# Two batches of the attention normalised and projected inside the last sequences of the first stage

**Trace summary.** How to read it: one execution, slowest core, us unless ns; L and a number is a source line. 1 busy time by engine, 2 the same in 40 slices (tenths; PEclk the granted TensorE clock), 3 DMA queues, 4 the chain that set the end, 5 groups by cost and what they waited for, 6 DMA issues and landing times. The chain is left out here.

```text
span 2145.9 us, 48278 instructions
## 1 busy us (share of the span) xinstructions
PE 2053.0 (96%) x16392; PEld 1747.2 (81%) x16392; DVE 1354.7 (63%) x2815; ACT 1116.7 (52%) x2216; POOL 963.6 (45%) x1062
## 2 busy tenths in 40 slices
PE   6999968999999999999997999999999999999997
PEld 6999965666666666657997999999988888888886
DVE  6888844677667667675645776788745454545452
ACT  6777743666666666655662333344345454545452
POOL 0000001355555556555744444444255656565653
PEclk9999986999999999999997999999999999999998
DMA  7766721123233333217984444454245454545442
GB/s 253 271 255 252 259 79 32 44 91 100 81 105 109 96 96 98 87 62 234 315 267 137 152 151 142 144 180 151 82 121 118 90 117 90 117 90 115 92 84 30
DMA packets 134519, 289.09 MB, mean 135 GB/s; under 512 B 23009, under 2 KB 64738, under 8 KB 128098
## 3 DMA queue, kind: packets, MB, share of 16 engines
q1 hardware_dynamic: 84322, 176.99, 25.0%
q0 software_dynamic: 50048, 110.14, 20.2%
HBM read 186.90 MB, written 95.42 MB: 132 GB/s over the span
## 5 line engine op out<-in xcount | busy, mean ns | idle before, releaser
L1057 DVE TENSOR_REDUCE neg_max<-ring 128x2 f32<-128x512 f32 (+1 forms) x384 | 250.5, 683 | 99.4 <-PE ring L1558 97.6
L828 POOL TENSOR_SCALAR_AFFINE_SELECT weights_diag<-weights_diag 128x512 f32<-128x512 f32 x256 | 158.4, 643 | 269.6 <-ACT weights_diag L940 269.4
L2753 POOL DMA_INDIRECT out<-eo,row_put x128 | 201.2, 1572 | 161.5 <-ACT eo L2817 136.5
L2891 DVE TENSOR_TENSOR ex_hid<-ex_up_ps,gelu 128x512 f32<-128x512 f32 x128 | 87.0, 689 | 172.0 <-ACT gelu L2801 172.0
L2801 ACT ACTIVATE gelu<-ex_gate_ps 128x512 f32<-128x512 f32 x128 | 76.3, 596 | 186.8 <-PE ex_up_ps L62 186.8
L2223 POOL DMA_INDIRECT picked_rows<-results,lo_row_now x128 | 133.4, 1042 | 56.0 <-issue 29.5
L940 ACT ACTIVATE weights_diag<-ring 128x512 f32<-128x512 f32 x256 | 138.5, 599 | 23.6 <-PE ring L1574 23.6
L60 PE MATMUL ex_down_ps<-ex_dn_lo,ex_hid_hi 128*128 128x256 f32 x512 | 145.0, 283 | 2.8 <-issue 2.8
L61 PE MATMUL ex_down_ps<-ex_dn_hi,ex_hid_lo 128*128 128x256 f32 x512 | 145.4, 284 | 0.0
L62 PE MATMUL ex_down_ps<-ex_dn_hi,ex_hid_hi 128*128 128x256 f32 x512 | 144.9, 283 | 0.0
L315 POOL DMA_DIRECT2D c<-c_sb x31 | 17.0, 549 | 279.8 <-DVE c_sb L381 279.8
(11 more groups left out here) (397 smaller groups left out, 7528.4 us busy)
## 6 DMA issues: line engine op xcount, KB each, us to landing
ug_raw<-in_w_ug SPq DMA_DIRECT2D x32, 1028.0 KB, 5.1
dn_raw<-in_w_dn SPq DMA_DIRECT2D x32, 640.0 KB, 5.2
q_t<-sorted_rows SPq DMA_DIRECT2D x136, 128.0 KB, 3.3
moe_w<-in_expert_gu SPq DMA_DIRECT2D x16, 1024.0 KB, 4.9
results<-c0n POOLq DMA_DIRECT2D x33, 256.0 KB
x_raw<-in_x_t SPq DMA_DIRECT2D x32, 256.0 KB, 5.1
c0n<-c SPq DMA_DIRECT2D x32, 256.0 KB, 4.3
c0r<-c SPq DMA_DIRECT2D x32, 256.0 KB
```

The source lines that it names most:

```text
L828: nc.gpsimd.affine_select(part, part, [[0, G], [1, P]], ALU.is_ge, 0.0, base=0, channel_multiplier=-1).then_inc(kept_done, 1)
L1057: nc.vector.tensor_reduce(out, src, AX_X, ALU.max, negate=True).then_inc(max_done, 1)
L2753: nc.gpsimd.indirect_dma_start(out=out_rows, out_offset=bass.IndirectOffsetOnAxis(ap=at, axis=0), in_=eo[c][:, n, :], in_offset=None, comp ...
L2891: nc.vector.tensor_tensor(hid[f % 2][:], up_ps[f % 2][:], gelu[f % 2][:], ALU.mult).then_inc(hid_done, 1)
```

**Old kernel.**

| what | value |
|---|---|
| time, median of 3 runs (lowest to highest) | 2150.08 us (2147.48 to 2150.25) |
| the profiled execution: time, span | 2147.56 us, 2145.9 us |
| TensorE busy, share of the span | 2053.0 us, 96% |
| VectorE, ScalarE, GpSimd busy | 63%, 52%, 45% |
| mean granted TensorE clock | 0.973 |

**Computes.**

```python
def _L0_cond_ref(x, opcode_onehot, W_up, b_up, W_gate, b_gate, W_down, b_down):
    expert = jnp.argmax(opcode_onehot, axis=-1)
    ...
    up = jnp.einsum('bsd,bhd->bsh', x, wu) + bu[:, None, :]
    gate = jnp.einsum('bsd,bhd->bsh', x, wg) + bg[:, None, :]
    hidden = jax.nn.silu(up) * gate
    out = jnp.einsum('bsh,bdh->bsd', hidden, wd) + bd[:, None, :]

def _rmsnorm(x, w):
    n = xf * jax.lax.rsqrt(jnp.mean(xf * xf, axis=-1, keepdims=True) + EPS)
    return n.astype(x.dtype) * w

def _gqa(x, wq, wk, wv, wo):
    q = (x @ wq.T).reshape(B, S, N_HEADS, HEAD_DIM)
    k = (x @ wk.T).reshape(B, S, N_KV_HEADS, HEAD_DIM)
    v = (x @ wv.T).reshape(B, S, N_KV_HEADS, HEAD_DIM)
    ...
h = x + _gqa(_rmsnorm(x, attn_norm_w), wq, wk, wv, wo)
```

**Change tried.** A new class, `Front`, holds the tiles, the two PSUM banks (`piece_a`, `piece_b`) and the semaphores of the steps that lead to queries, keys and values. Its methods are the former functions of the attention. The first stage, whose last three turns are now written out, calls them for batches 0 and 1 in the bodies of sequences 27 to 31 and after them. Batch 0 is turned in body 29 and projected in body 30; batch 1 is turned in body 31 behind the up and gate products, and projected ahead of the last down product. The attention begins with pass START = -1. The wait for the last stores to `c0` moves from the end of the first stage into that pass, on SyncE. The output tiles `eo` of the last stage now take the place of two query tiles.

```diff
@@ cond_ffn_phase, sync
+            with sp.Fori(2, PAIRS - WRITTEN_OUT) as j:
+                load_pair(j)
+            for b in range(Front.BATCHES):
+                sp.wait_ge(c0_out[b], 16)
+                front.load(sp, b)
+            for j in range(PAIRS - WRITTEN_OUT, PAIRS):
+                load_pair(j)
             load_down(PAIRS - 1, 1)
+            sp.wait_ge(front.a_free, 1)
+            front.move_odd_heads(sp, 0, front.q_t[0])
             sp.wait_ge(c0_done, B)
             sp.dma_start(c0[B - 1:B].rearrange("b p t d -> (b p) t d"), c0_sb[1][:]).then_inc(c0_last, 16)
-            for p in range(2):
-                sp.wait_ge(c0_out[p], 16 * (PAIRS - p))
-            sp.wait_ge(c0_last, 16)
+            sp.wait_ge(front.a_free, 2)
+            front.move_odd_heads(sp, 1, front.q_t[1])
@@ scalar
                 silu(j, par, 1)
+                if is_at(j, par, 31):
+                    front.norm_high(act, 1)
                 hid_high(j, par, 0)
                 if has_next and not (isinstance(j, int) and j == PAIRS - 1):
                     x_high(j + 1, par)
+                if is_at(j, par, 30):
+                    front.normalise(act, 1)
                 hid_high(j, par, 1)
-
-            rolled(act, first, body, lambda: None)
+                if is_at(j, par, 27):
+                    front.square_sums(act, 0)
+                elif is_at(j, par, 28):
+                    front.normalise(act, 0)
+                    front.square_sums(act, 1)
+                elif is_at(j, par, 29):
+                    front.norm_high(act, 0)
+                elif is_at(j, par, 30):
+                    front.keep_q(act, 0, front.q_t[0])
+
+            rolled(act, first, body, lambda: front.keep_q(act, 1, front.q_t[1]), WRITTEN_OUT)
@@ gpsimd
                 if has_prev:
                     store(*before(j, par))
+                for b in range(Front.BATCHES):
+                    if is_at(j, par, 28 + b):
+                        front.roots(pool, b)
@@ vector
                 hidden(j, par, 1)
+                if is_at(j, par, 31):
+                    front.norm_low(dve, 1)
                 hid_low(j, par, 0)
...
                 hid_low(j, par, 1)
+                if is_at(j, par, 27):
+                    front.mean_squares(dve, 0)
+                elif is_at(j, par, 28):
+                    front.mean_squares(dve, 1)
+                elif is_at(j, par, 29):
+                    front.norm_low(dve, 0)
+                elif is_at(j, par, 30):
+                    front.keep_kv(dve, 0, front.k_t[0], front.v[0])
+
+            def last():
+                front.keep_kv(dve, 1, front.k_t[1], front.v[1])
+                finish(PAIRS - 1, 1)
@@ tensor
                 up_gate(j, par)
+                if is_at(j, par, 31):
+                    front.turn_norm(pe, 1, at.ident)
+                if is_at(j, par, 29):
...
+                    front.turn_norm(pe, 0, at.ident)
+                elif is_at(j, par, 30):
+                    project(0)
                 if has_prev:
                     down(*before(j, par))
+            def project(b):
+                pe.wait_ge(front.b_free, 2 * b + 1)
+                until(pe, front.a_free, b)
+                front.keys_values(pe)
+                for c in range(QB):
+                    front.queries(pe, c)
+
+            def last():
+                project(1)
+                down(PAIRS - 1, 1)
@@ class Front
+    def square_sums(self, act, b):
+        act.wait_ge(self.c0n_in[b % 2], 16 * (b // 2) + 16)
...
+            self.nc.scalar.activation(self.squares[:], self.c0n[b % 2][:, t, :], ACT.Square, accum_out=self.ssq[:, t:t + 1]).then_inc(self.ssq_done, 1)
+    def roots(self, pool, b):
+        pool.wait_ge(self.msq_done, b + 1)
...
+        self.nc.gpsimd.tensor_tensor(self.rstd[:], self.msq[:], self.minus_half[:, 0:TT], ALU.pow).then_inc(self.rstd_done, 1)
+    def normalise(self, act, b):
+        act.wait_ge(self.rstd_done, b + 1)
+        for t in range(TT):
+            self.nc.scalar.activation(self.normed[:, t, :], self.c0n[b % 2][:, t, :], ACT.Copy, scale=self.rstd[:, t:t + 1]).then_inc(self.normed_done, 1)
+    def turn_norm(self, pe, b, ident):
+        until(pe, self.b_free, 2 * b)
+        pe.wait_ge(self.normed_done, 2 * b + 2)
...
@@ attention_phase
-        FIRST, LAST = -3, B - 1
+        FIRST, START, LAST = -3, -1, B - 1
...
+                if i[1] == START:
+                    for p in range(2):
+                        sp.wait_ge(front.c0_out[p], 16 * (PAIRS - p))
+                    sp.wait_ge(front.c0_last, 16)
+                    front.load(sp, 2)
```

More of the change, by code:

```diff
@@ L164, in cond_ffn_phase, with is_at @@
         c0_done = sem("c0_done")
-        c0_out = [sem(f"c0_out{p}") for p in range(2)]
-        c0_last = sem("c0_last")
+        c0_out, c0_last = front.c0_out, front.c0_last
+        WRITTEN_OUT = 3
+        def is_at(j, par, i):
+            return isinstance(j, int) and 2 * j + par == i
         block = ctx.enter_context(nc.Block())
@@ L216, in _, with load_pair @@
             load_down(1, 0)
-            with sp.Fori(2, PAIRS) as j:
+            def load_pair(j):
                 load_up_gate(j, 0)
@@ L412, in body @@
                 hid_low(j, par, 1)
-            rolled(dve, first, body, lambda: finish(PAIRS - 1, 1))
+                if is_at(j, par, 27):
[9 more added lines that the diff above has]
+                finish(PAIRS - 1, 1)
+            rolled(dve, first, body, last, WRITTEN_OUT)
         @block.tensor
@@ L453, in body @@
                 up_gate(j, par)
+                if is_at(j, par, 31):
+                    front.turn_norm(pe, 1, at.ident)
+                if is_at(j, par, 29):
+                    pe.wait_ge(at.const_in, 16 * at.LOADS)
+                    pe.wait_ge(at.w_hi_done, at.HIGHS)
+                    pe.wait_ge(at.w_lo_done, at.LOWS)
+                    front.turn_norm(pe, 0, at.ident)
+                elif is_at(j, par, 30):
+                    project(0)
                 if has_prev:
                     down(*before(j, par))
-            rolled(pe, lambda: None, body, lambda: down(PAIRS - 1, 1))
+            def project(b):
[7 more added lines that the diff above has]
+                down(PAIRS - 1, 1)
+            rolled(pe, lambda: None, body, last, WRITTEN_OUT)
 EPS = 1e-6
@@ L473, with __init__, sb, set @@
 RULES = 64 + EM * EM
-def attention_phase(nc, sem, c0, at, x, sums, sorted_rows, results, routes, shared, we_source, later_weights, shared_sources, ended):
+class Front:
+    BATCHES = 2
+    def __init__(self, nc, ctx, bank_ctx, sem, at, c0):
+        def sb(name, shape, dt=F32):
+            return ctx.enter_context(nc.sbuf_tensor(name, shape, dt))
+        self.nc, self.at, self.c0 = nc, at, c0
+        self.minus_half = sb("at_minus_half", [P, 2 * TT])
+        self.c0n = [sb(f"c0n{p}", [P, TT, D]) for p in range(2)]
+        self.squares = sb("squares", [P, D])
+        self.ssq = sb("ssq", [P, TT])
+        self.msq = sb("msq", [P, TT])
+        self.rstd = sb("rstd", [P, TT])
+        self.normed = sb("normed", [P, TT, D])
+        self.nt_hi = sb("nt_hi", [P, KT, S], F32R)
+        self.nt_lo = sb("nt_lo", [P, KT, S], F32R)
+        self.q_t = [sb(f"q_t{n}", [P, G, S]) for n in range(self.BATCHES)]
+        self.k_t = [sb(f"k_t{n}", [P, S]) for n in range(self.BATCHES)]
+        self.v = [sb(f"v{n}", [P, TT, NKV, 32]) for n in range(self.BATCHES)]
+        self.piece_a = bank_ctx.enter_context(nc.psum_tensor("piece_a", [P, 512], F32))
+        self.piece_b = bank_ctx.enter_context(nc.psum_tensor("piece_b", [P, 512], F32))
+        self.set_done = sem("front_set_done")
+        self.c0_out = [sem(f"c0_out{p}") for p in range(2)]
+        self.c0_last = sem("c0_last")
+        self.c0n_in = [sem(f"c0n_in{p}") for p in range(2)]
+        self.ssq_done = sem("ssq_done")
+        self.msq_done = sem("msq_done")
+        self.rstd_done = sem("rstd_done")
+        self.normed_done = sem("normed_done")
+        self.norm_t_done = sem("at_norm_t_done")
+        self.nt_hi_done = sem("nt_hi_done")
+        self.kv_done = sem("kv_done")
+        self.queries_done = sem("queries_done")
+        self.odd_heads_in = [sem(f"odd_heads_in{p}") for p in range(2)]
+        self.a_free = sem("a_free")
+        self.b_free = sem("b_free")
+    def set(self, pool):
+        self.nc.gpsimd.memset(self.minus_half[:], -0.5).then_inc(self.set_done, 1)
+        for v in self.v:
+            self.nc.gpsimd.memset(v[:], 0.0).then_inc(self.set_done, 1)
+        pool.wait_ge(self.set_done, 1 + self.BATCHES)
+        for v in self.v:
+            self.nc.gpsimd.memset(v[:, :, :, HD:HD + 1], 1.0).then_inc(self.set_done, 1)
+    def load(self, sp, b):
+        until(sp, self.normed_done, 2 * b - 2)
+        sp.dma_start(self.c0n[b % 2][:], self.c0[b:b + 1].rearrange("b p t d -> (b p) t d")).then_inc(self.c0n_in[b % 2], 16)
+    def square_sums(self, act, b):
+        act.wait_ge(self.c0n_in[b % 2], 16 * (b // 2) + 16)
```

(149 more changed lines are left out.)

58 lines of the change are left out of this document (15 added, 43 removed).

**Predicted.** TensorE was taken to bound the first stage, followed by a chain with nothing beside it. Scores 12.5 us earlier, a pass 6.5 shorter and about 2.5 from the clock made about 21.5: 2128.5 us, range 2120 to 2136.

**After the run.** The kernel needs nearly the same time, 0.35% less.

| kernel | median us (lowest to highest) | runs | ratio to before, 95% interval |
|---|---|---|---|
| before | 2149.71 (2147.48 to 2150.42) | 6 | |
| changed | 2142.72 (2140.08 to 2145.03) | 6 | 0.9965 (0.9955 to 0.9976) |

The change makes the kernel 7.0 us faster, a third of the 21.5 us forecast, outside the range. The profiled execution took 2145.03 us (span 2143.4), the slowest of its six; the profiled one of before, 2147.56 us, is near the fastest of its own.

The account below looks back on a forecast made before the run.

Parts of the forecast that it names:

- a gain from a higher clock: Whole change: less idling should keep the clock up, about 2.5 us more gained.
- Scores 12.5 us earlier: Start of attention: first scores of batch 0 at 310.5 us instead of 323.03, 12.5 us earlier.
- the moved work: First stage, TensorE: keys, values, queries and turn of two batches take 7.3 us, 1.6 filling a wait: +5.7.
- 1.5 of stall: First stage: ScalarE's in-order wait for the root, some 4 us against 2.25 slack, adds 1.5 us on TensorE.
- the way to a slower time that the prediction named: Last five sequences: in-order waits on ScalarE, VectorE and TensorE stall each 5 us or more, ending near 2156 us.
- The handover from the end of the last down to the first scores: Between first stage and attention: about 2.5 us, from 307.8 to scores at 310.5.
- The pass from the scores to the turned maxima, 14.5 us, shrinks to 8: Attention start-up, batch 0: the pass loses one projection and shrinks to about 8 us, another 6.5 gained.
- Later stages unchanged: Behind the attention's start-up: the later stages follow unchanged, leaving about 21.5 us gained in all.
- The moved chain itself: Load, square sums, root, normalise, turn, project and move of odd heads, run for two batches under the first stage.

Follow-up runs that it names:

- the fillers: Changed kernel plus unread matmuls: 28 between the stages, 18 behind each of batch 0's first two score rounds, 5 at four places next pass; 2125.88 us, ratio 0.9889.
- fillers in the passes alone: Changed kernel plus unread matmuls in the two start-up passes (18 + 18 and 4 x 5), none between the stages; another chip; 2129.79 us, ratio 0.9908.
- the changed one again: Changed kernel run again without edit, beside the kernel before on the same chip; 2137.90 us, ratio 0.9936.
- the one with fillers in the gap: Changed kernel plus 28 unread 128x256 matmuls on TensorE behind its last down product; 2140.71 us, ratio 0.9955.

**Why the prediction was wrong.**

The prediction forecast 2128.5 us, 21.5 us less than before; 2142.72 was measured, 7.0 less. Of the 14.5 us that were missing, 0.7 were missing at the first scores of the attention, 2.2 more in the pass behind them and 4.1 more up to the last maxima of the attention; 2.5 are a gain from a higher clock that did not come, and about 5 were lost behind the attention.

**Scores 12.5 us earlier: nearly held, by luck**, as two errors cancel. The last down product was to end 7.2 us later than before and came 6.1 later: the moved work took 6.7 us instead of 7.3, and TensorE's only wait at the end of the first stage was 0.4 us, where 1.5 of stall were forecast (ScalarE waited 2.8 us for the root, not 4). So the way to a slower time that the prediction named, stalls of 5 us in each of the last five sequences, did not come. The handover from the end of the last down to the first scores took 4.6 us, not 2.5, for which no row had been given. The scores came 11.8 us earlier. (The 300.25 us that the prediction calls the start of the last down product is the start of its last matmul; the product starts at 297.42. The sum counts from its end and is not touched by this.)

**The pass from the scores to the turned maxima, 14.5 us, shrinks to 8: right for full clock only.** 14.5 us less the projection of 4.5 are 10; the other 2 had no row. At half clock the pass took 10.17 us (311.20 to 321.37); with the fillers, at full clock, 8.07, and 16 of its score products 1.15 us instead of 2.09.

**Later stages unchanged: not borne out in full, and not settled.** At the last maxima of the attention the changed kernel led by 12.0 us in one trace and 12.2 in another. In the first only 2.5 us were left at the end, in the second 9.5; the first six runs had a median 7.0 us under the kernel before, four runs on another occasion 12.1. The trace of the kernel before is itself 2 us under its median, so the losses look about that much too large. In the first trace four waits for gathered rows behind the attention took 2.4 us, against 0.9 in two before the change; most of the rest went between 1128 and 1554 us, before the last stage. Measured by the medians, the lead at the last maxima shrinks by 5.0 us in the first six runs and by 5.5 with fillers in the passes alone, on another chip, but by only 0.1 to 1.5 in three kernels that ran together on one chip (the changed one again, the one with fillers in the gap, and the one with fillers in gap and passes). So the loss differs from occasion to occasion; why stays open. It is the smaller part: about 5 of the 14.5 us that were missing.

**The moved chain itself was sized well.** Up to the first turned maxima the prediction counts 19 us for it (12.5 and 6.5). The changed kernel had 16.1 there, and with the clock held by fillers 18.3 (319.22 against 337.49).

**What to carry to other kernels.**

Before dense TensorE work is moved out of a thin stretch, read the granted clock there window by window, and ask which work brought it back: the stretch that is left may run at half clock, here 44 us of it at a cost of about 13. Cheap matmuls that nobody reads, placed in waits that exist anyway, show what the clock costs and can give it back. And a lead is best read at several points on the way: here it was 16.1 us at the first turned maxima, 12.0 at the last ones and 2.5 at the end of one trace.

**What was not expected of the hardware.**

TensorE counted as busy 9.41 and 9.67 of 10 us while its clock stood at half; its busy share alone hid the loss. The kernel with fillers in the gap and in both start-up passes, which does 84 matmuls more than the changed kernel, is the fastest of those measured (2125.88 us). With most of the gap between the stages filled but the passes left thin, the clock fell all the same, at 312 us, and stayed down for 48 us. And the projection of batch 2, dense matmuls for over 4 us on end from 338.75 us on, did not bring it back before 353.
